# An attention layer with experts in fp32 on 8 cores: the four late probability rows of a group scaled on ScalarE, the four early ones on VectorE

## Chip, cores and metric

One Trainium2 chip, all 8 cores, each with its own program run on its own share of the queries; no core waits for another. The metric is the device time of the slowest core in microseconds (us), the median of several executions.

## The reference

Two sequences of 1024 tokens, 512 wide, go through a layer norm; the result goes through causal attention with 32 query heads of 128 in 8 groups (one key and value head for 4 query heads), and through a base projection plus a gated mixture of 8 low-rank experts. Both are added to the input.

```python
xn = _layernorm(x, axis=-1)
q = hidden_states @ Wq + bq          # 32 heads of 128; k, v: 8 heads of 128
q = _rope(q, pos); k = _rope(k, pos)
scores = jnp.einsum('bgrsd,bgtd->bgrst', qg, k) / jnp.sqrt(jnp.float32(D))
scores = jnp.where(causal[None, None, None], scores, jnp.finfo(scores.dtype).min)
probs = jax.nn.softmax(scores, axis=-1)
ctx = jnp.einsum('bgrst,bgtd->bgrsd', probs, v)
return ctx @ Wo + bo
...
x = x + _L0_attn_ref(xn, ...) + _L0_ffn_ref(xn, ...)
```

## The kernel before

A core holds one of the two sequences and every fourth of its queries: 256 queries, 1024 keys. All fp32 products are made of three products of fp32r parts: an operand is split into a high part (a copy that rounds, `..._high`, on ScalarE) and a low part (the difference, `..._low`, on VectorE when the source is in PSUM, on GpSimd when it is in SBUF), and TensorE adds high x high, high x low and low x high.

The work is done in 8 groups, g = 0 to 7, after a first stage g = -1 in which x is normalised and turned. A group takes the four query heads that share a key head. Their queries are laid out in ST = 8 **rows** t = 0 to 7: row t has 128 queries of the four heads (32 each), and sees (t + 1) x 128 keys, so a row of scores is 128 x 128 to 128 x 1024. Rows 0 to 3 are the **early** half (TC = 4), rows 4 to 7 the **late** half. For each row: `score` (TensorE, into PSUM), `highest` (VectorE, the negated maximum `row_max`), `exponentials` (ScalarE, into the SBUF tile `prob`, with the sum of the row taken along and read out by a second short instruction), `norm` (VectorE: `row_inv` = 1 / `row_sum`, then the row of `prob` scaled by it, in place). Then the probabilities are transposed on TensorE in 10 **chunks** of up to 512 columns, 3 of the early half and 7 of the late one (`turn_prob`); each chunk is split by `prob_high` and `prob_low` into `probT` and multiplied by V (`attend`). `ctx_high` and `ctx_low` split a half's result, and `project_out` multiplies it by Wo, a group later.

Beside it, a group makes the next group's work: four projections of Q and K (Q01, K0, Q23, K1) whose rotation is begun on VectorE (`cross`) and ended on GpSimd (`rotate`), and the V projection, two of 16 pieces each 24 steps. Results of projections, of V and of the transposes go through a ring of three PSUM banks in a fixed order of jobs: `take_bank` waits until the job three places earlier has been read.

The order of every engine's instructions is written out by tables: a group has 24 steps, and an entry of `NORM_AT`, `EXP_AT`, `TURN_AT` and so on is the step in which that engine issues item k of the group; an entry of 24 or more means that many steps later, in the next group. Each engine goes through the steps on its own, items of a step in the order of the calls in its block, and takes its instructions strictly in order; semaphores alone hold engines together. The scaling and what surrounds it is set by

```python
MAX_AT = (0, 1, 2, 2, 7, 11, 14, 17)
NORM_AT = (3, 6, 6, 6, 10, 15, 16, 19)
CROSS_AT = (2, 10, 14, 17)
EXP_AT = (3, 3, 3, 3, 7, 10, 16, 17)
TURN_AT = (13, 14, 16, 19, 22, 23, 25, 26, 30, 30)
CTX_HIGH_AT = (18, 33)
WO_HIGH_AT = (17, 21, 37, 40)
```

So chunk 3, the first late one, is issued in step 19 and waits on `p_normed` for all 8 rows of its group; within a step VectorE calls `cross`, `norm`, `highest`, `v_low`, `ctx_low`, `prob_low` in this order, and ScalarE `exponentials`, `v_high`, `prob_high`, `ctx_high`, `rotated_high`, `high_o` (the Wo copy).

Of the kernel before, what the change touches and what calls it, by code (L numbers as in the profile page):

```python
# [26 lines left out]
ST = S // P  # L27
XT = QT + ST
CH = 512
TC = CH // P  # L30
# [12 lines left out]
NC = len(CHUNKS)  # L43
# [21 lines left out]
OUT_AT = (36, 39, 42, 42)  # L65

MAX_AT = (0, 1, 2, 2, 7, 11, 14, 17)
NORM_AT = (3, 6, 6, 6, 10, 15, 16, 19)
CROSS_AT = (2, 10, 14, 17)
V_LOW_AT = (6, 18)  # L70
P_LOW_AT = (14, 14, 16, 21, 22, 23, 25, 28, 32, 33)
CTX_LOW_AT = (21, 35)

EXP_AT = (3, 3, 3, 3, 7, 10, 16, 17)
V_HIGH_AT = (4, 16)
P_HIGH_AT = (14, 14, 16, 19, 21, 22, 22, 27, 30, 33)
CTX_HIGH_AT = (18, 33)
# [52 lines left out]
def due(g, s, at):  # L130

    found = []
    for back in (2, 1, 0):
        for k, step in enumerate(at):
            if step == s + back * STEPS:
                found.append((g - back, k))
    return found


def first(g, s, at):  # L140
    return [k for i, k in due(g, s, at) if i == -1]


def of_group(g, s, at):
    return [i * len(at) + k for i, k in due(g, s, at) if 0 <= i < GROUPS]


def of_next(g, s, at):

    return [(i + 1) * len(at) + k for i, k in due(g, s, at) if 0 <= i < GROUPS - 1]  # L150
# [45 lines left out]
def build(nc, x, xq, wq, wk, wv, wo, bqkv, bo, wbase, bbase, wgate, bthr, badapt, tables, qtables,  # L196
# [3 lines left out]
    ACT = mybir.ActivationFunctionType  # L200
    AX = mybir.AxisListType
    ctx = ExitStack()
    with ctx:
        def sb(name, shape, dt=f32):
            return ctx.enter_context(nc.sbuf_tensor(name, shape, dt))

        def sem(name):
            return ctx.enter_context(nc.semaphore(name))
# [29 lines left out]
        row_inv = sb("row_inv", [P, ST])  # L238
# [25 lines left out]
        def bank(kind, n):  # L264
            return ring[:, place[kind, n] % RING, :]
# [28 lines left out]
        exp_done = sem("exp_done")  # L294
        inv_ready = sem("inv_ready")
        p_normed = sem("p_normed")
        p_turned = sem("p_turned")
        p_hi, p_lo = sem("p_hi"), sem("p_lo")
        pv_done = sem("pv_done")
# [18 lines left out]
        def prob_at(t):  # L318

            if t >= TC:  # L320
                return sum((u + 1) * P for u in range(TC, t))
            return sum((u + 1) * P for u in (*range(TC, ST), *range(t)))

        def prob_row(t):
            return prob[:, prob_at(t):prob_at(t) + (t + 1) * P]
# [6 lines left out]
        def blocks(c):  # L332


            half, keys = CHUNKS[c % NC]
            found, at = [], 0
            for j in keys:
                first = max(j, TC * half)
                n = (TC * half + TC - first) * P
                found.append((j, first, at, n))  # L340
                at += n
            return found, at
# [254 lines left out]
        def _(act):  # L597
            def copy(to, source):
                return act.activation(to, source, ACT.Copy)  # L599
# [38 lines left out]
            def x_norm(t):  # L638
                stage = next(n for n, of in enumerate(STAGES) if t < of.stop)
                act.wait_ge(rstd_ready, stage + 1)  # L640
                act.activation(x_row(t), x_row(t), ACT.Identity, bias=rstd[:, 3, t:t + 1],
                               scale=rstd[:, 4, t:t + 1]).then_inc(xn_ready, 1)

            def x_high(t):
                act.wait_ge(x_turned, t + 1)
                copy(x_part(t)[:, HI], turned(t).rearrange("p (k s) -> p k s", k=KT))\
                    .then_inc(x_hi, 1)
# [15 lines left out]
            def exponentials(n):  # L663
                g, t = divmod(n, ST)
                act.wait_ge(max_ready, n + 1)
                if g:
# [3 lines left out]
                act.activation(prob_row(t), score_row(t), ACT.Exp, bias=row_max[:, t:t + 1],  # L670
                               accum_out=row_sum[:, t:t + 1]).then_inc(exp_done, 1)

            def prob_high(c):
                _, n = blocks(c)
                act.wait_ge(p_turned, c + 1)
                if c >= PARTS:
                    act.wait_ge(pv_done, c - PARTS + 1)
                copy(probT[:, c % PARTS, HI, 0:n], bank("pt", c)[:, 0:n]).then_inc(p_hi, 1)
# [12 lines left out]
            for g in range(-1, GROUPS + 1):  # L691
                for s in range(STEPS):
                    for t in first(g, s, X_NORM_AT):
                        x_norm(t)
                    for t in first(g, s, X_HIGH_AT):
                        x_high(t)
                    for k in first(g, s, FIRST_HIGH_AT):
                        kind, n = FIRST_WEIGHTS[k]
                        first_high[kind](n)
                    for n in of_group(g, s, EXP_AT):  # L700
                        exponentials(n)
                    for n in first(g, s, FIRST_V_HIGH_AT) + of_next(g, s, V_HIGH_AT):
                        v_high(n)
                    for n in of_group(g, s, P_HIGH_AT):
                        prob_high(n)
                    for n in of_group(g, s, CTX_HIGH_AT):
                        ctx_high(n)
                    for n in first(g, s, FIRST_ROT_HIGH_AT) + of_next(g, s, ROT_HIGH_AT):
                        rotated_high(n)
                    for n in of_heads(g, s, WO_HIGH_AT):  # L710
                        high_o(n)
                    if not 0 <= g < GROUPS:
                        continue
                    if s == WV_HIGH_AT[0] and g % 2 == 0:
                        high_v(g // 2 + 1)
                    if s == WQ_HIGH_AT[0]:
                        high_q(2 * (g + 1) + 1)
                    if s == WQ_HIGH_AT[1] and g < GROUPS - 1:
                        high_q(2 * (g + 2))
                    if s == WK_HIGH_AT[0] and g < GROUPS - 1:  # L720
                        high_k(g + 2)
                    if g < GROUPS - 1:
                        continue
                    for n in range(2):
                        if LAST_WQ_AT[n] == s:
                            high_q(LAST_WO + n)
                    for n in range(QT):
                        if GATE_COPY_AT[n] == s:
                            act.wait_ge(gate_done, n + 1)
                            act.wait_ge(rot_lo, GROUPS * UNITS)  # L730
                            copy(gate_rows[:, n, :], bank("gate", n)[:, 0:NGATE])\
                                .then_inc(gate_copied, 1)
                    if s == GATE_EXP_AT:
                        act.wait_ge(gate_max, 1)
                        act.wait_ge(bthr_ok, 1)
                        for t in range(QT):
                            act.activation(gate[:, 0, t, :],
                                           gate_rows[:, t, E * R:E * R + E], ACT.Exp,
                                           bias=thr[:, 0, t:t + 1],
                                           accum_out=thr[:, 1, t:t + 1]).then_inc(gate_exp, 1)  # L740
                        act.activation(thr[:, 2, :], gate_rows[:, :, E * R + E], ACT.Exp,
                                       bias=bthr_wide[:, 1:2], scale=-1.0).then_inc(gate_exp, 1)
                    if s == GATED_AT:
                        act.wait_ge(gated_turned, 1)
                        copy(gated_parts[:, HI, :], bank("gturn", 0)[:, 0:QT * P])\
                            .then_inc(gated_hi, 1)

        @block.vector
        def _(dve):
# [54 lines left out]
            def norm(n):  # L804
                g, t = divmod(n, ST)
                dve.wait_ge(exp_done, n + 1)
                dve.reciprocal(row_inv[:, t:t + 1], row_sum[:, t:t + 1]).then_inc(inv_ready, 1)
                dve.wait_ge(inv_ready, n + 1)
                dve.tensor_scalar(prob_row(t), prob_row(t), row_inv[:, t:t + 1], None, ALU.mult)\  # L809
                    .then_inc(p_normed, 1)  # L810
# [60 lines left out]
            for g in range(-1, GROUPS + 1):  # L871
                for s in range(STEPS):
# [17 lines left out]
                    for n in first(g, s, FIRST_CROSS_AT) + of_next(g, s, CROSS_AT):  # L890
                        cross(n)
                    for n in of_group(g, s, NORM_AT):
                        norm(n)
# [26 lines left out]
        def _(pe):  # L920
# [86 lines left out]
            def turn_prob(c):  # L1007
                found, _ = blocks(c)
                half = CHUNKS[c % NC][0]
                pe.wait_ge(p_normed, c // NC * ST + (ST if half else TC))  # L1010
                to = take_bank("pt", c)
                for j, first, at, n in found:
                    tiles = to[:, at:at + n].rearrange("p (r t i) -> p t r i", r=RH, i=RI)
                    for t in range(first, TC * half + TC):
                        mm = pe.matmul(tiles[:, t - first, :, :],  # L1015
                                       prob_row(t)[:, j * P:(j + 1) * P],
                                       ident[:, :], is_transpose=True)
                mm.then_inc(p_turned, 1)
# [166 lines left out]
```

## Time and profile before

| | |
|---|---|
| median of 3 runs | 388.32 us (386.15 to 388.8) |
| the profiled execution | 387.32 us |
| its spans, first to last instruction | 380.9 to 384.9 us over the cores |
| busy on the slowest core, share of 384.9 us | TensorE 91%, weight loads 80%, VectorE 69%, GpSimd 53%, ScalarE 49% |
| the chain that ended last | TensorE 74%, VectorE 13%, GpSimd 4%, ScalarE 4%, DMA 3% |

A busy TensorE is pipelined and the ends of its instructions are modelled, so an instruction can begin up to some 0.2 us before the one ahead of it is shown to end. Engine names in the rows: PE is TensorE, DVE VectorE, ACT ScalarE, POOL GpSimd. All times in the rows are us from the start of core 2's span, unless ns are named.

### The profile page before, as it was taken

To read this page: it belongs to the slowest core of one execution; us is meant where nothing else is said; L and a number is where in the kernel's file an instruction comes from. 1 tells how busy PE (TensorE), PEld (TensorE's weight loads), DVE (VectorE), ACT (ScalarE), POOL (GpSimd) and SP (SyncE) were. 2 spreads that over 40 slices of the span, in tenths; PEclk is the share of its full clock that TensorE was granted. 3 is DMA by queue.
4 is the path that set the end of the run, shared out by engine and by line. 5 is a ranking of instruction groups with operands and counts; after the bars stand their busy time and mean duration, and the time that the engine had idled before them with its cause. 6 is when DMAs were issued, how large, how long until landed. Compare 5 with 4: busy or idle time off the path is not lost.

```text
span 384.4 us, 5963 instructions; the slowest of 8 cores (380.9 to 384.9 us)
## 1 busy us (share of the span) xinstructions
PE 351.4 (91%) x2176; PEld 306.2 (80%) x2176; DVE 264.4 (69%) x500; ACT 188.6 (49%) x363; POOL 206.0 (54%) x158
## 2 busy tenths in 40 slices
PE   0675799879999999999999999999999999999996
PEld 0664687769898888879888989888888898788885
DVE  2466358966787587876786778767786768865652
ACT  1545424643554554663464346555446446555450
POOL 2465845573349533883466525963296247834630
PEclk9988999989999999999999999999999999999999
DMA  6940301122102301141102310160114011361101
GB/s 179 281 175 35 106 35 61 49 84 109 30 26 78 115 2 55 56 139 54 55 8 82 106 55 2 55 193 0 56 55 137 2 56 54 101 147 57 55 0 55
DMA packets 12540, 28.84 MB, mean 75 GB/s; under 512 B 1504, under 2 KB 1632, under 8 KB 12512
## 3 DMA queue, kind: packets, MB, share of 16 engines
q1 hardware_dynamic: 12512, 28.47, 23.7%
q8 instruction: 17, 0.28, 0.3%
q14 instruction: 11, 0.09, 0.1%
HBM read 27.94 MB, written 0.52 MB: 74 GB/s over the span
## 4 chain that ended last, share of the span: by engine, by line
PE 74%; DVE 13%; POOL 4%; ACT 4%; DMA 3%; issue 2%; ACTq 0%; DVEq 0%; POOLq 0%
PE ring L933 31%; PE attended L933 11%; PE summed_out L933 11%; PE scores L933 11%; PE ring L1015 8%; DVE crossed L787 3%; DVE prob L809 2%; DVE row_max L801 2%; ACT prob L670 2%; DVE rot L784 1%; DMA wo_raw<-in_xq 1%; DMA wv_raw<-in_wv 1%; DVE stats L862 1%; PE scores L1003 1%; DVE probT L815 1%
## 5 line engine op out<-in xcount | busy, mean ns | idle before, releaser
L670 ACT ACTIVATE prob<-scores,row_max 128x128 f32<-128x128 f32 (+3 forms) x64 | 47.3, 740 | 73.1 <-DVE row_max L801 72.9
L520 POOL TENSOR_TENSOR rot<-rot,crossed 128x512 f32<-128x512 f32 x31 | 40.0, 1290 | 51.4 <-DVE crossed L787 51.4
L933 PE MATMUL scores<-kT,qT 128*128 128x512 f32 (+3 forms) x288 | 64.4, 354 | 2.2 <-ACT prob L670 2.2
L815 DVE TENSOR_TENSOR probT<-ring,probT 128x512 fp32r<-128x512 f32 (+1 forms) x80 | 49.9, 634 | 22.9 <-ACT probT L599 22.1
L933 PE MATMUL attended<-probT,v 128*128 128x512 f32 (+3 forms) x288 | 63.1, 355 | 0.3 <-DVE probT L815 0.3
L599 ACT ACTIVATE probT<-ring 128x512 fp32r<-128x512 f32 (+1 forms) x80 | 44.0, 551 | 24.3 <-PE ring L1015 19.8
L503 POOL TENSOR_TENSOR wo_parts<-wo_raw,wo_parts 128x512 fp32r<-128x512 f32 x28 | 40.1, 1432 | 29.3 <-ACT wo_parts L599 29.3
L933 PEld LDWEIGHTS scores<-kT,qT 128*128 128x128 f32 x288 | 48.2, 191 | 8.5 <-ACT prob L670 2.2
L933 PE MATMUL ring<-xnT,wk_parts 128*128 128x512 f32 x192 | 49.6, 409 | 4.2 <-DVE xnT L752 4.2
L503 POOL TENSOR_TENSOR wq_parts<-wq_raw,wq_parts 128x1024 fp32r<-128x1024 f32 x16 | 38.7, 2420 | 26.1 <-ACT wq_parts L599 26.1
L801 DVE TENSOR_REDUCE row_max<-scores 128x1 f32<-128x128 f32 (+3 forms) x64 | 47.0, 752 | 6.7 <-PE scores L1003 6.0
L933 PEld LDWEIGHTS attended<-probT,v 128*128 128x128 f32 x288 | 46.2, 190 | 5.9 <-DVE probT L815 1.4
L933 PE MATMUL ring<-xqT,wq_parts 128*128 128x256 f32 x360 | 47.9, 291 | 1.9 <-DVE xqT L752 1.5
L933 PEld LDWEIGHTS ring<-wv_parts,xnT 128*128 128x128 f32 x384 | 48.0, 190 | 2.0 <-DVE crossed L787 0.9
L933 PE MATMUL ring<-wv_parts,xnT 128*128 128x256 f32 x384 | 48.8, 283 | 0.5 <-DVE crossed L787 0.5
L933 PEld LDWEIGHTS ring<-xqT,wq_parts 128*128 128x128 f32 x360 | 46.3, 198 | 3.0 <-issue 1.9
L1015 PE MATMUL ring<-ident,prob 128*128 128x128 f32 x288 | 42.5, 280 | 5.3 <-DVE prob L809 4.8
L933 PEld LDWEIGHTS ring<-xnT,wk_parts 128*128 128x128 f32 x192 | 36.0, 194 | 13.7 <-issue 4.4
L809 DVE TENSOR_SCALAR prob<-prob,row_inv 128x128 f32<-128x128 f32 (+3 forms) x64 | 43.5, 680 | 2.3
L933 PE MATMUL summed_out<-wo_parts,ctxT 128*128 128x512 f32 x168 | 42.9, 397 | 0.0
L1015 PEld LDWEIGHTS ring<-ident,prob 128*128 128x128 f32 x288 | 33.1, 144 | 9.2 <-DVE prob L809 6.2
L525 POOL TENSOR_TENSOR qT<-rot,qT 128x512 fp32r<-128x512 f32 x16 | 23.4, 1459 | 26.9 <-ACT qT L599 26.9
(98 smaller groups left out, 423.9 us busy)
## 6 DMA issues: line engine op xcount, KB each, us to landing
wq_raw<-in_wq SPq DMA_DIRECT2D x15, 512.0 KB, 3.5
wo_raw<-in_wo SPq DMA_DIRECT2D x28, 256.0 KB, 2.7
prob<-in_x SPq DMA_DIRECT2D x4, 512.0 KB, 11.3
wk_raw<-in_wk SPq DMA_DIRECT2D x8, 256.0 KB, 3.0
wv_raw<-in_wv SPq DMA_DIRECT2D x4, 512.0 KB, 3.4
cos_sin<-in_tables SPq DMA_DIRECT2D x2, 512.0 KB, 12.8
wq_raw<-in_wbase SPq DMA_DIRECT2D x2, 512.0 KB, 5.9
wq_raw<-in_wo SPq DMA_DIRECT2D x2, 512.0 KB, 3.5
```

Of the source, the lines that this page charges most:

```text
L503: pool.tensor_tensor(parts[:, LO], raw, parts[:, HI].bitcast(f32), ALU.subtract)\
L520: pool.tensor_tensor(rot[:, u % ROT, :], rot[:, u % ROT, :], crossed_row(u), ALU.add).then_inc(rotated, 1)
L525: pool.tensor_tensor(rotated_part(u, LO), rot_row(u), rotated_part(u, HI).bitcast(f32), ALU.subtract)\
L599: return act.activation(to, source, ACT.Copy)
L670: act.activation(prob_row(t), score_row(t), ACT.Exp, bias=row_max[:, t:t + 1], accum_out=row_sum[:, t:t + 1]).then_inc(exp_done, 1)
L784: dve.scalar_tensor_tensor(rotated_to, source, bias[:, b:b + 1], table[:, 0], ALU.add, ALU.mult)
L787: last = dve.scalar_tensor_tensor(crossed_to[to:to + D // 2], source[of:of + D // 2], bias[of:of + D // 2, b:b + 1], table[of:of + D // 2, 1],
L801: dve.reduce_max(row_max[:, t:t + 1], score_row(t), AX.X, negate=True)\
L809: dve.tensor_scalar(prob_row(t), prob_row(t), row_inv[:, t:t + 1], None, ALU.mult)\
L815: dve.tensor_tensor(probT[:, c % PARTS, LO, 0:n], bank("pt", c)[:, 0:n], probT[:, c % PARTS, HI, 0:n].bitcast(f32), ALU.subtract)\
L933: mm = pe.matmul(to, lhs[a], rhs[b], start=first and n == 0, stop=last and n == 2)
L1015: mm = pe.matmul(tiles[:, t - first, :, :], prob_row(t)[:, j * P:(j + 1) * P], ident[:, :], is_transpose=True)
```

## The change

The reciprocal of every row stays on VectorE, with rows 5 and 7 moved from steps 15 and 19 to 13 and 18. The scaling of the late rows 4 to 7 goes to ScalarE, as a copy with a per-partition scale (`late_norm`), in steps 11, 15, 17 and 18, called after `prob_high` and ahead of `ctx_high`. A new semaphore `late_normed` releases the late transposes; `p_normed` now counts the early rows alone.

```diff
-NORM_AT = (3, 6, 6, 6, 10, 15, 16, 19)
+NORM_AT = (3, 6, 6, 6, 10, 13, 16, 18)
...
+LATE_NORM_AT = (11, 15, 17, 18)
...
+            def late_norm(n):
+
+                g, t = n // TC, n % TC + TC
+                act.wait_ge(inv_ready, g * ST + t + 1)
+                act.activation(prob_row(t), prob_row(t), ACT.Copy, scale=row_inv[:, t:t + 1])\
+                    .then_inc(late_normed, 1)
+
...
                     for n in of_group(g, s, P_HIGH_AT):
                         prob_high(n)
+                    for n in of_group(g, s, LATE_NORM_AT):
+                        late_norm(n)
                     for n in of_group(g, s, CTX_HIGH_AT):
                         ctx_high(n)
...
             def norm(n):
                 g, t = divmod(n, ST)
                 dve.wait_ge(exp_done, n + 1)
+                if t >= TC and g:
+                    dve.wait_ge(late_normed, (g - 1) * TC + t - TC + 1)
                 dve.reciprocal(row_inv[:, t:t + 1], row_sum[:, t:t + 1]).then_inc(inv_ready, 1)
+                if t >= TC:
+                    return
                 dve.wait_ge(inv_ready, n + 1)
...
-                pe.wait_ge(p_normed, c // NC * ST + (ST if half else TC))
+                if half:
+                    pe.wait_ge(late_normed, (c // NC + 1) * TC)
+                else:
+                    pe.wait_ge(p_normed, (c // NC + 1) * TC)
```

On ScalarE, in group 1 from the exponential of row 6 (896 columns) to the context copy of the early half (`ctxT`), the queue before is this; in brackets stand the semaphores that an instruction waits for:

```order
L670 ACTIVATE prob,row_sum<-scores,row_max 128x896 [waits p_turned,max_ready]
L599 ACTIVATE v<-ring 128x512 [waits pv_done,v_done]
L599 ACTIVATE probT<-ring 128x384 [waits pv_done,p_turned]
L599 ACTIVATE wo_parts<-wo_raw 128x512 [waits out_done,wo_in1]
L599 ACTIVATE wk_parts<-wk_raw 128x512 [waits proj_done,wk_in]
L670 ACTIVATE prob,row_sum<-scores,row_max 128x1024 [waits p_turned,max_ready]
L599 ACTIVATE wo_parts<-wo_raw 128x512 [waits out_done,wo_in0]
L685 ACTIVATE ctxT<-attended,bias 128x512 [waits out_done,pv_done]
```

The same place on ScalarE in the changed kernel:

```order
L672 ACTIVATE prob,row_sum<-scores,row_max 128x896 [waits p_turned,max_ready]
L601 ACTIVATE v<-ring 128x512 [waits pv_done,v_done]
L601 ACTIVATE probT<-ring 128x384 [waits pv_done,p_turned]
L601 ACTIVATE wo_parts<-wo_raw 128x512 [waits out_done,wo_in1]
L601 ACTIVATE wk_parts<-wk_raw 128x512 [waits proj_done,wk_in]
L672 ACTIVATE prob,row_sum<-scores,row_max 128x1024 [waits p_turned,max_ready]
L679 ACTIVATE prob<-prob,row_inv 128x896 [waits inv_ready]
L601 ACTIVATE wo_parts<-wo_raw 128x512 [waits out_done,wo_in0]
L679 ACTIVATE prob<-prob,row_inv 128x1024 [waits inv_ready]
L694 ACTIVATE ctxT<-attended,bias 128x512 [waits out_done,pv_done]
```

The copies of rows 6 and 7 stand behind the exponential of row 7, with the Wo copy between them, and ahead of the context copy.

On VectorE, in group 0 from the crossing of K0 to the maximum of row 6, the queue before is this (`rot` and `crossed` are the two halves of a crossing):

```order
L784 SCALAR_TENSOR_TENSOR rot<-ring,bias,cos_sin 128x512 [waits rotated,rot_lo,proj_done]
L787 SCALAR_TENSOR_TENSOR crossed<-ring,bias,cos_sin 64x512 x2
L807 RECIPROCAL row_inv<-row_sum 128x1 [waits exp_done]
L809 TENSOR_SCALAR prob<-prob,row_inv 128x640 [waits inv_ready]
L801 TENSOR_REDUCE row_max<-scores 128x1 [waits scored]
L784 SCALAR_TENSOR_TENSOR rot<-ring,bias,cos_sin_q 128x8x32 [waits rotated,rot_lo,proj_done]
L787 SCALAR_TENSOR_TENSOR crossed<-ring,bias,cos_sin_q 64x8x32 x2
L784 SCALAR_TENSOR_TENSOR rot<-ring,bias,cos_sin_q 128x8x32
L787 SCALAR_TENSOR_TENSOR crossed<-ring,bias,cos_sin_q 64x8x32 x2
L801 TENSOR_REDUCE row_max<-scores 128x1 [waits scored]
```

The same place on VectorE in the changed kernel:

```order
L795 SCALAR_TENSOR_TENSOR rot<-ring,bias,cos_sin 128x512 [waits rotated,rot_lo,proj_done]
L798 SCALAR_TENSOR_TENSOR crossed<-ring,bias,cos_sin 64x512 x2
L820 RECIPROCAL row_inv<-row_sum 128x1 [waits exp_done]
L812 TENSOR_REDUCE row_max<-scores 128x1 [waits scored]
L820 RECIPROCAL row_inv<-row_sum 128x1 [waits exp_done]
L795 SCALAR_TENSOR_TENSOR rot<-ring,bias,cos_sin_q 128x8x32 [waits rotated,rot_lo,proj_done]
L798 SCALAR_TENSOR_TENSOR crossed<-ring,bias,cos_sin_q 64x8x32 x2
L795 SCALAR_TENSOR_TENSOR rot<-ring,bias,cos_sin_q 128x8x32
L798 SCALAR_TENSOR_TENSOR crossed<-ring,bias,cos_sin_q 64x8x32 x2
L812 TENSOR_REDUCE row_max<-scores 128x1 [waits scored]
```

The scaling of row 4 is gone from between its reciprocal and the maximum of row 5, and the reciprocal of row 5 now stands ahead of the crossing of Q23. TensorE's order is the same in both kernels; only the semaphore of the late transposes is another.

## Rows read from the trace of the kernel before

**Rows 1.** Spans and mean granted TensorE clock of the cores, core 2.
```profile
core 2: 384.9 us, clock 0.987
```

**Rows 2.** Busy time by stretch, around group 3: us, then busy us (instructions).
```profile
178.00:219.00 41.00, 40.84 (x262) 36.04 (x261) 30.38 (x57) 20.60 (x41) 22.00 (x15) 1.00 0.19 59
```

**Rows 3.** TensorE's waits: who for whom, us in total, times, longest.
```profile
PE ring L1015 <- DVE prob L809: 4.8, 4, 2.5
```

**Rows 4.** Timeline of TensorE: start, length, engine, operation, [idle before <- releaser].
```profile
70.63 1.51 PE L933 MATMUL scores<-kT,qT 128*128 128x512 f32 x6 [1.41 <-ACT prob L670]
...
84.58 2.80 PE L1015 MATMUL ring<-ident,prob 128*128 128x128 f32 x12 [2.50 <-DVE prob L809]
...
168.71 1.53 PE L1015 MATMUL ring<-ident,prob 128*128 128x128 f32 x12 [0.77 <-DVE prob L809]
...
170.91 0.60 PE L1015 MATMUL ring<-ident,prob 128*128 128x128 f32 x4
...
209.32 1.48 PE L1015 MATMUL ring<-ident,prob 128*128 128x128 f32 x12
...
211.79 0.63 PE L1015 MATMUL ring<-ident,prob 128*128 128x128 f32 x4 [0.16 <-DVE probT L815]
```

**Rows 5.** Timeline of ScalarE after the exponential of row 7, groups 0, 2, 3.
```profile
83.34 0.19 ACT L670 ACTIVATION_READ_ACCUMULATOR prob<-scores,row_max 128x1 f32 x1
83.43 0.62 ACT L599 ACTIVATE wo_parts<-wo_raw 128x512 fp32r<-128x512 f32 x1
83.95 0.68 ACT L685 ACTIVATE ctxT<-attended,bias 128x512 fp32r<-128x512 f32 x1
...
166.42 0.19 ACT L670 ACTIVATION_READ_ACCUMULATOR prob<-scores,row_max 128x1 f32 x1
...
207.96 0.19 ACT L670 ACTIVATION_READ_ACCUMULATOR prob<-scores,row_max 128x1 f32 x1
```

**Rows 6.** Timeline of VectorE: scalings in groups 0 and 2, and group 3.
```profile
67.20 1.49 DVE L809 TENSOR_SCALAR prob<-prob,row_inv 128x640 f32<-128x640 f32 x1
...
166.84 1.81 DVE L809 TENSOR_SCALAR prob<-prob,row_inv 128x1024 f32<-128x1024 f32 x1
...
203.37 0.75 DVE L784 SCALAR_TENSOR_TENSOR rot<-ring,bias,cos_sin 128x512 f32<-128x512 f32 x1 [1.52 <-PE ring L933]
...
205.68 1.23 DVE L801 TENSOR_REDUCE row_max<-scores 128x1 f32<-128x1024 f32 x1
...
208.38 0.75 DVE L809 TENSOR_SCALAR prob<-prob,row_inv 128x1024 f32<-128x1024 f32 x1
```

**Rows 7.** Groups of ScalarE by shape: xcount | busy us, mean ns | idle before.
```profile
L599 ACT ACTIVATE wq_parts<-wq_raw 128x1024 fp32r<-128x1024 f32 x16 | 16.9, 1054 | 6.2 <-DMA wq_raw<-in_wq 5.9 <-DMA wq_raw<-in_wo 0.4
...
L670 ACT ACTIVATE prob<-scores,row_max 128x1024 f32<-128x1024 f32 x8 | 8.9, 1116 | 17.6 <-DVE row_max L801 17.6
L670 ACT ACTIVATE prob<-scores,row_max 128x896 f32<-128x896 f32 x8 | 8.0, 994 | 0.3 <-DVE row_max L801 0.3
...
L641 ACT ACTIVATE prob<-prob,rstd 128x512 f32<-128x512 f32 x8 | 6.1, 804 | 9.1 <-POOL rstd L552 9.1
```

**Rows 8.** Timelines in group 0: VectorE's crossing of Q23, TensorE's V projection.
```profile
71.45 0.98 DVE L787 SCALAR_TENSOR_TENSOR crossed<-ring,bias,cos_sin_q 64x256 f32<-64x256 f32 x2
...
72.49 3.14 PE L933 MATMUL ring<-wv_parts,xnT 128*128 128x256 f32 x24
```

**Rows 9.** Timelines in group 7: ScalarE's accumulator read, TensorE's late transposes.
```profile
364.58 0.19 ACT L670 ACTIVATION_READ_ACCUMULATOR prob<-scores,row_max 128x1 f32 x1
...
367.18 0.60 PE L1015 MATMUL ring<-ident,prob 128*128 128x128 f32 x4
```

**Rows 10.** TensorE by stretch in group 0: us, busy us, granted clock, DMA.
```profile
84.50:86.00 1.50, 1.43 (x7) 0.54 0.45 172
...
88.00:89.00 1.00, 1.00 (x10) 0.98 0.91 373
```

**Rows 11.** Timeline of GpSimd in group 2, beside the scaling at 166.84.
```profile
168.07 1.72 POOL L503 TENSOR_TENSOR wo_parts<-wo_raw,wo_parts 128x512 fp32r<-128x512 f32 x1
```

More of the change, by code:

```diff
@@ L296, in build @@
         p_normed = sem("p_normed")
+        late_normed = sem("late_normed")
         p_turned = sem("p_turned")
```

## The prediction

> **What bounds the kernel now.** I read the spans of the cores first: core 2 is the slowest of the profiled execution, 384.9 us, at a granted clock of 0.987 [rows 1]. The execution itself took 387.32 us, so 2.4 us lie outside the span; the median of the three runs is 388.32, 1.0 more. Then the table of busy time by stretch: in 41 us around group 3, TensorE is busy 40.84 us, VectorE 30.38, ScalarE 20.60 [rows 2]. A group is bound by TensorE alone, and moving work between two engines with slack can only matter through TensorE's waits. The list of waits says which of them the scaling makes: four, 4.8 us together, the longest 2.50 [rows 3].
>
> The timeline of TensorE shows where they are [rows 4]: always at the first late transpose, chunk 3 of a group, which wants all four late rows scaled. Group 0 waits 2.50 us there (it has no output projection to fill the gap), group 2 waits 0.77, and groups 4 and 6 repeat group 2 with 0.76. Groups 1, 3 and 5 (group 3 is shown) start it without a wait, but wait 0.16 at the next transposes. One more wait, 1.41 us in group 0 at 70.63, is for an exponential that stood behind a scaling on VectorE. What releases the late transposes is a fixed chain: VectorE crosses the second half of K, having waited 1.52 us for TensorE's projection, takes the maximum of row 7, ScalarE does its exponential, VectorE the reciprocal and the scaling [rows 5, 6].
>
> **What the change moves.** It takes 32 scalings off VectorE and puts 32 copies on ScalarE, both in-order queues. The lengths of single scalings vary (0.75 and 1.81 us for the same 1024 columns [rows 6]), but VectorE is not the bound, so only their places count. Rows 4 and 5 of a group find ScalarE with time to spare, and I cost them at nothing; the cover is ScalarE's idle half [rows 2], and without it they would delay the exponentials of rows 5 and 6, which TensorE needs only several us later.
>
> **The term that decides: rows 6 and 7.** On ScalarE's queue the copy of row 6 stands behind the exponential of row 7, although its reciprocal is done long before; then comes the Wo copy of the same step, then the copy of row 7. So between the end of that exponential and the transposes there are now two copies and a Wo copy, where there was one scaling.
>
> What a copy costs: a plain 1024-column copy out of SBUF takes 1.054 us [rows 7]. One with a scale from a column is not in the trace. The normalisation of x, 512 columns with a scale and a bias column, takes 0.804 [rows 7] against 0.62 for a plain copy of 512 [rows 5], so 0.09 for each column operand. I take 1.145 us for row 7. The exponentials of 1024 and 896 columns differ by 0.12 [rows 7], so row 6 takes 1.02. An instruction gives its engine free about 0.1 us before its end (the Wo copy of 0.62 is followed after 0.52 [rows 5]): 0.92 for row 6 and 0.52 for Wo. The first starts 0.09 after the accumulator read [rows 5], and TensorE starts 0.06 after its releaser's end (168.65 to 168.71 [rows 4, 6]). From the accumulator read of row 7 to the transposes: 0.09 + 0.92 + 0.52 + 1.145 + 0.06 = 2.74 us.
>
> - Group 2 (and 4, 6): 166.42 + 2.74 = 169.16 instead of 168.71: 0.45 us later, three times 1.35.
> - Group 3 (and 1, 5): 207.96 + 2.74 = 210.70 instead of 209.32, 1.38 later. Of that 0.27 comes back: chunk 6 stood 2.47 us after chunk 3 there, since the context copy on ScalarE held VectorE's low parts up, and 2.20 in group 2. The context copy is pushed back with the rest, and I make the low part of chunk 3 ready 0.2 us before 210.70 + 2.20. So 1.11, three times 3.33.
> - Group 0: 83.34 + 2.74 = 86.08 instead of 84.58. The 1.41 us wait of group 0 does go: without the 1.49 us scaling of row 4 the maximum of row 5 starts at 67.2. But the reciprocal of row 5 has moved to step 13, ahead of the crossing of Q23, and waits there for the exponential of row 5, which ends near 69.2 (TensorE's 70.63 less 1.41 and the hop). The crossing then starts at 69.4 and ends at 72.34 instead of 72.43, and the V projection, whose bank it frees, starts at 72.40 instead of 72.49 [rows 8]. The wait changes its place, and 0.09 is gained: 85.99, which is 1.41 later.
> - Group 7: 364.58 + 0.09 + 0.92 + 1.145 + 0.06, with no Wo copy between, is 366.80, before TensorE comes to these transposes at 367.18 [rows 9]. Nothing; the cover is the expert product ahead of them, and 0.4 us of it are left.
>
> Sum: 1.35 + 3.33 + 1.41 = 6.1 us. With no price for the column operand (0.09 less on both copies) it is 0.18 less in seven groups, 4.8; with twice that price, as the normalisation pays for two operands, 7.35. Nothing else pays VectorE's relief out: the maximum of row 7 stands behind a crossing that waits for TensorE before and after.
>
> **The clock.** Group 0's wait of 2.50 us is followed in core 2 by a granted clock of 0.54 from 84.5, back to 0.98 by 88 [rows 10]: the level of 1.2 GHz in place of 2.4, about 3.4 us at half speed, some 1.7 lost. The twelve transposes show it: 2.80 us against 1.53 in group 2 [rows 4]. The wait becomes 4.0 us. Between nothing left to lose (1.7 back) and the same loss once more (1.7), I take 0.8, nearer to more, since the idle before it grows. The other waits become about 1.1 to 1.2 us, below the 1.41 at 70.63 that is followed by normal speed (1.51 us for six matmuls [rows 4]); they cost no clock.
>
> 6.1 + 0.8 = 6.9 us: 394.2 on the profiled execution, 395.2 on the median. I give 394.8.
>
> **A rule against it.** With the scaling of 1024 columns at 0.75 us on VectorE and a copy at about 1.1 on ScalarE [rows 6, 7], the change of engine alone would cost 0.4 in groups 0, 1, 3 and 5 and give 0.67 in the three where the scaling took 1.81: almost nothing in sum. It is the place in the queue that gives the 6.1. The Trainium skill, page "ScalarE: Activation LUTs", section "Rules for kernel authors", says to put multiplications on VectorE and not on ScalarE. By that rule alone the sum would be about -0.4 us; by the queue it is 6.1.
>
> **The rivals.**
> - *No change.* The 1.81 us scaling of group 2 ran beside GpSimd instructions, one of which took 1.72 [rows 11], and the same scaling took 0.75 in group 3. If the late scalings leave VectorE, that collision goes; if the copies were then no later than an undisturbed scaling, the three even waits of 0.77 would vanish: -2.3, 385.0 to 386.0, or with half of my stalls about 388. The Trainium skill, page "SBUF — State Buffer", section "Who interferes with whom", names the port pair that VectorE and GpSimd share; the two rows agree with it. Against: what takes the scaling's place ends later still. 0.08.
> - *Faster.* VectorE, relieved, delivers row 7 so early that every wait goes: 2.50 + 0.77 + 0.76 + 0.76 + 1.41 = 6.2 us, 381.1 to 382.1. For it: VectorE is busy 30.4 us of 41 [rows 2]. Against: it idled 1.52 us right before the crossing that row 7 stands behind [rows 6]. It decides from where the exponential of row 7 starts 1.4 us nearer to TensorE's projection. 0.04.
> - *Much slower.* Six waits of over 1 us among dense work each draw the low clock as in group 0: 6 x 1.7 = 10 us more, 405. Against: the 1.41 and 0.77 us waits of before did not. 0.07.
>
> **How the numbers follow.** Forecast 0.81. Its bounds: 4.8 - 1.7 = 3.1 on the profiled 387.3 gives 390.4; 7.35 + 1.7 = 9.05 on the median gives 397.4. The range, 390 to 398, holds this case and little of the rivals. About 1% is what a measurement of this kernel tells from no change, 3.9 us here; the low end of the forecast is inside it, with about 0.03. So faster 0.04, same 0.11 (0.08 + 0.03), slower 0.85.
>
> **What would show it.** In the profile after: every group but the last waits at the first late transpose, about 1.0 to 1.2 us, 4.0 in group 0, released by ScalarE's copy; copies of about 1.02 and 1.14 us after the exponential of row 7; the wait at 70.63 gone and one of 1.3 before the V projection of group 0; no new wait in group 7. I am wrong if the copy of row 6 runs before that exponential, if the copies take far less than 1 us, or if the granted clock falls in the middle groups.

## The result, and the profile after

The changed kernel takes 394.67 us, median of 6 runs (394.02 to 395.56), against 387.6 for the kernel before, median of 6 (386.15 to 388.8): a ratio of 1.0177 [1.0155, 1.0199], 1.8% slower. The profiled execution took 394.3 us, and core 6 was the slowest, with a span 7.5 us longer than that of [rows 1]. All ratios here, of the experiments too, leave out runs in which one half of the chip was disturbed by a lower clock.

```profile
core 6: 392.4 us, clock 0.987
```

Of the page after, the busy times: us, share of the span, instructions.

```profile
PE 351.9 (90%) x2176; PEld 306.5 (78%) x2176; DVE 234.7 (60%) x468; ACT 214.3 (55%) x395; POOL 198.9 (51%) x158
```

VectorE has gone from 69% to 60%, ScalarE from 49% to 55%, and the kernel is slower: none of these shares tells it. The list of TensorE's waits does (us in total, times, longest). Its first row answers to [rows 3], with seven waits in place of four and 11.3 us in place of 4.8. The second is a wait of 0.45 in group 7 and one of 0.82 that was there before; the third is the V projection of group 0.

```profile
PE ring L1033 <- ACT prob L679: 11.3, 7, 4.0
...
PE scores L948 <- ACT prob L672: 1.3, 2, 0.8
PE ring L948 <- DVE crossed L798: 1.2, 1, 1.2
```

The timeline of TensorE has them in their places, against [rows 4, 8, 9]: the scores of group 0 that waited 1.41 us start without a wait; then the V projection, the first late transposes of group 0, a stretch of group 3, and group 7.

```profile
69.38 1.49 PE L948 MATMUL scores<-kT,qT 128*128 128x512 f32 x6
...
72.50 3.14 PE L948 MATMUL ring<-wv_parts,xnT 128*128 128x256 f32 x24 [1.23 <-DVE crossed L798]
...
86.09 2.82 PE L1033 MATMUL ring<-ident,prob 128*128 128x128 f32 x12 [4.00 <-ACT prob L679]
...
204.30 0.49 PE L1033 MATMUL ring<-ident,prob 128*128 128x128 f32 x3
...
214.91 1.53 PE L1033 MATMUL ring<-ident,prob 128*128 128x128 f32 x12 [1.22 <-ACT prob L679]
...
217.11 0.61 PE L1033 MATMUL ring<-ident,prob 128*128 128x128 f32 x4
...
222.41 0.61 PE L1033 MATMUL ring<-ident,prob 128*128 128x128 f32 x4
...
367.89 1.66 PE L948 MATMUL scores<-kT,qT 128*128 128x512 f32 x6 [0.45 <-ACT prob L672]
...
374.87 0.60 PE L1033 MATMUL ring<-ident,prob 128*128 128x128 f32 x4
```

Groups 1, 2, 4, 5 and 6 repeat the wait of 1.22 us of group 3. ScalarE's timeline in group 3 shows what it waits for, against [rows 5]:

```profile
212.17 0.19 ACT L672 ACTIVATION_READ_ACCUMULATOR prob<-scores,row_max 128x1 f32 x1
212.26 1.03 ACT L679 ACTIVATE prob<-prob,row_inv 128x896 f32<-128x896 f32 x1
213.19 0.62 ACT L601 ACTIVATE wo_parts<-wo_raw 128x512 fp32r<-128x512 f32 x1
213.71 1.14 ACT L679 ACTIVATE prob<-prob,row_inv 128x1024 f32<-128x1024 f32 x1
```

From the accumulator read of row 7 at 212.17 to the transposes at 214.91 there are 2.74 us: the copy of row 6, the Wo copy, the copy of row 7. There is no gap between them; the queue itself is the wait.

**A stage to compare by.** In each group I take the time from the last early transposes (chunk 2, x3 at 204.30 above) to the first late ones (chunks 3 to 5, x12 at 214.91), from there to chunk 6 (x4 at 217.11), and on to chunk 7 (x4 at 222.41). Their sum is one number per group that also holds idle time too short for the list of waits. The table is worked out from such starts, in groups 1 to 5, where the sums of one kind of group agree within 0.15 us; the experiments' rows belong to the next section.

| kernel | to the late transposes | to chunk 6 | to chunk 7 | sum |
|---|---|---|---|---|
| before, groups 1, 3, 5 | 9.23 | 2.48 | 5.33 | 17.04 |
| before, groups 2, 4 | 10.15 | 2.20 | 5.30 | 17.65 |
| after | 10.61 | 2.20 | 5.30 | 18.11 |
| row 6 ahead | 9.84 | 2.20 | 5.30 | 17.34 |
| Wo behind | 10.08 | 2.57 | 5.32 | 17.97 |
| both | 9.50 | 2.57 | 5.31 | 17.38 |
| Wo behind chunk 3 | 9.50 | 2.20 | 5.66 | 17.36 |
| row 7 on VectorE, groups 1, 3, 5 | 9.23 | 2.48 | 5.32 | 17.03 |
| row 7 on VectorE, groups 2, 4 | 9.51 | 2.19 | 5.32 | 17.02 |
| rows 6 and 7 on VectorE, groups 2, 4 | 9.88 | 2.17 | 5.30 | 17.35 |

So the change costs 1.07 us in an odd group and 0.46 in an even one.

### The profile page after: what moved, and what is told of

Same layout as the page of the kernel before. It is cut to its first block, busy times and chain, and to the rows that moved or that the text cites. A ratio compares the mean times of both kernels' runs of the same rounds, so it can differ in the third digit from the quotient of the medians.

```text
span 392.4 us, 5991 instructions; the slowest of 8 cores (388.6 to 392.4 us)
## 1 busy us (share of the span) xinstructions
PE 351.9 (90%) x2176; PEld 306.5 (78%) x2176; DVE 234.7 (60%) x468; ACT 214.3 (55%) x395; POOL 198.9 (51%) x158
## 4 chain that ended last, share of the span: by engine, by line
PE 69%; DVE 13%; ACT 7%; POOL 4%; issue 3%; DMA 3%; DVEq 0%; ACTq 0%; POOLq 0%
PE ring L948 31%; PE scores L948 10%; PE attended L948 10%; PE summed_out L948 8%; PE ring L1033 8%; DVE crossed L798 4%; DVE row_max L812 3%; ACT prob L672 3%; DVE rot L795 2%; ACT prob L679 2%; DMA wo_raw<-in_xq 1%; DMA wv_raw<-in_wv 1%; ACT wo_parts L601 1%; PE scores L1018 1%; DVE stats L877 1%
## 5 line engine op out<-in xcount | busy, mean ns | idle before, releaser
L505 POOL TENSOR_TENSOR wo_parts<-wo_raw,wo_parts 128x512 fp32r<-128x512 f32 x28 | 36.1, 1291 | 41.1 <-ACT wo_parts L601 41.1
L1033 PE MATMUL ring<-ident,prob 128*128 128x128 f32 x288 | 43.0, 283 | 11.3 <-ACT prob L679 11.3
L948 PE MATMUL ring<-xnT,wk_parts 128*128 128x512 f32 x192 | 48.1, 399 | 3.8 <-DVE xnT L763 3.8
L948 PEld LDWEIGHTS ring<-xnT,wk_parts 128*128 128x128 f32 x192 | 34.8, 188 | 13.1 <-issue 4.1
L527 POOL TENSOR_TENSOR qT<-rot,qT 128x512 fp32r<-128x512 f32 x16 | 20.7, 1297 | 26.9 <-ACT qT L601 26.9
L948 PEld LDWEIGHTS summed_out<-wo_parts,ctxT 128*128 128x128 f32 x168 | 30.1, 189 | 5.4
```

Source lines behind the costliest of these rows:

```text
L505: pool.tensor_tensor(parts[:, LO], raw, parts[:, HI].bitcast(f32), ALU.subtract)\
L527: pool.tensor_tensor(rotated_part(u, LO), rot_row(u), rotated_part(u, HI).bitcast(f32), ALU.subtract)\
L948: mm = pe.matmul(to, lhs[a], rhs[b], start=first and n == 0, stop=last and n == 2)
L1033: mm = pe.matmul(tiles[:, t - first, :, :], prob_row(t)[:, j * P:(j + 1) * P], ident[:, :], is_transpose=True)
```

## Experiments

The theory after the result: the loss is the **place** of two copies in ScalarE's queue (row 6 and Wo ahead of row 7). Its rivals: the **engine** (a copy on ScalarE is dearer than a scaling on VectorE, wherever it stands), the **reciprocals** that were moved on VectorE, and the **clock**. Each edit below is made on the changed kernel.

**Row 6 ahead.** Row 6's copy is issued before row 7's exponential.

```diff
-LATE_NORM_AT = (11, 15, 17, 18)
+LATE_NORM_AT = (11, 15, 16, 18)
```

> The copy of row 6 one step earlier, ahead of the exponential of row 7. Queue theory (the place on ScalarE costs, not the engine): its 0.93 us leaves the chain, TensorE's wait at the late transposes falls from 1.22 to about 0.3 us and from 4.00 to about 3.1 in group 0, seven times 0.93 = 6.5 us off 394.7: 388.2 (387 to 389.5). Engine theory (a copy on ScalarE is longer than a scaling on VectorE, wherever it stands): no change, 393 to 395.5. Clock theory (most of the loss is the low clock after group 0's wait): at most 1 to 3 us off, 392 to 394.

Measured: 388.17 us, 1.0031 [1.0013, 1.0049] against the kernel before. The wait falls from 1.22 to 0.47 us in six groups, and in group 0 from 4.00 to 3.07.

```profile
85.22 2.82 PE L1033 MATMUL ring<-ident,prob 128*128 128x128 f32 x12 [3.07 <-ACT prob L679]
...
210.25 1.53 PE L1033 MATMUL ring<-ident,prob 128*128 128x128 f32 x12 [0.47 <-ACT prob L679]
```

All 32 copies are still on ScalarE, and 1.5 of the 1.8% are gone; the engine theory allowed for no change, the clock theory for 392 us at best. I had 0.3 for the wait; in place of 0.09 the Wo copy starts 0.25 us after the accumulator read there.

**Wo behind.** The other half: row 7's copy is issued ahead of the Wo copy.

```diff
-LATE_NORM_AT = (11, 15, 17, 18)
+LATE_NORM_AT = (11, 15, 17, 17)
```

> The copy of row 7 right behind that of row 6, both still behind the exponential of row 7, the Wo copy behind them. Queue theory: only the Wo copy's 0.52 us leaves the chain: waits of 0.70 us instead of 1.22, 3.5 in group 0, 3.6 us off: 391.0 (390 to 392). Engine theory: 393 to 395.5. Clock theory: 393 to 394.5.

Measured: 392.6 us, 1.0147 [1.012, 1.0174], above the range expected. The wait at the late transposes is 0.70, as expected, but a new one stands at chunk 6, in six groups:

```profile
213.20 1.53 PE L1033 MATMUL ring<-ident,prob 128*128 128x128 f32 x12 [0.70 <-ACT prob L679]
...
215.77 0.63 PE L1033 MATMUL ring<-ident,prob 128*128 128x128 f32 x4 [0.20 <-DVE probT L830]
```

The Wo copy now delays the context copy and the high part of chunk 3, on which VectorE's low part waits: 0.52 gained, 0.37 given back (2.57 for 2.20 in the table).

**Both.**

```diff
-LATE_NORM_AT = (11, 15, 17, 18)
+LATE_NORM_AT = (11, 15, 16, 17)
```

> The copy of row 6 ahead of the exponential of row 7, that of row 7 directly behind it, the Wo copy last. All four copies stay on ScalarE. Queue theory: the copy of row 7 starts when its reciprocal is done, 1.13 us earlier than now; waits of about 0.1 us in groups 1 to 6 and 2.9 in group 0; 7 x 1.13 = 7.9 off: 386.8 (385.8 to 388.5), no slower than the kernel before. Engine theory: 393 to 395.5. Clock theory: 392 to 394.

Measured: 387.72 us, 1.0024 [1.0009, 1.0039]. The first late transposes of groups 1 to 6 show no wait. ScalarE's timeline in group 3, and TensorE's:

```profile
208.85 0.19 ACT L672 ACTIVATION_READ_ACCUMULATOR prob<-scores,row_max 128x1 f32 x1
209.27 1.15 ACT L679 ACTIVATE prob<-prob,row_inv 128x1024 f32<-128x1024 f32 x1 [0.23 <-DVE row_inv L820]
```

```profile
210.47 1.53 PE L1033 MATMUL ring<-ident,prob 128*128 128x128 f32 x12
...
213.04 0.63 PE L1033 MATMUL ring<-ident,prob 128*128 128x128 f32 x4 [0.20 <-DVE probT L830]
```

That no wait is listed doesn't mean that nothing holds TensorE: it starts 0.05 us after the copy's end (209.27 + 1.15), and the stage has 9.50 where a free one has 9.23. Chunk 6 again waits 0.20. The engine theory (time near that of after) is refuted as the cause of the loss; what is left for the engine comes below.

**Reciprocals back** to their steps of before:

```diff
-NORM_AT = (3, 6, 6, 6, 10, 13, 16, 18)
+NORM_AT = (3, 6, 6, 6, 10, 15, 16, 19)
```

> Only the reciprocals of rows 5 and 7 back in their old steps 15 and 19; the copies stay where the change put them. Queue theory: the chain at the late transposes is the same (waits of 1.22 us stay); in group 0 the crossing of Q23 no longer waits for the exponential of row 5, so the wait of 1.23 us before the V projection falls to about 0.8: 394.3 (393.5 to 395). A rival, that VectorE's queue is held up by these reciprocals and this is what costs: 388 to 390.

Measured: 395.06 us, 1.0217 [1.0192, 1.0241], just above the range expected. The V projection's wait falls from 1.23 to 0.83, the 1.22 stay, and the 0.45 of group 7 becomes 1.99, which I had not expected: row 5's copy waits for its later reciprocal, ahead of row 6's exponential. The rival is refuted.

```profile
363.90 0.49 ACT L601 ACTIVATE probT<-ring 128x384 fp32r<-128x384 f32 x1 [1.04 <-PE ring L1033]
365.83 0.93 ACT L679 ACTIVATE prob<-prob,row_inv 128x768 f32<-128x768 f32 x1 [1.43 <-DVE row_inv L820]
366.67 0.99 ACT L672 ACTIVATE prob<-scores,row_max 128x896 f32<-128x896 f32 x1
```

**Row 5 later**, on top of both: its reciprocal in step 15, its copy in step 16, behind row 6's exponential.

```diff
-NORM_AT = (3, 6, 6, 6, 10, 13, 16, 18)
+NORM_AT = (3, 6, 6, 6, 10, 15, 16, 18)
...
-LATE_NORM_AT = (11, 15, 17, 18)
+LATE_NORM_AT = (11, 16, 16, 17)
```

> The third run's kernel (387.7), with the copy of row 5 moved behind the exponential of row 6 and the reciprocal of row 5 back in step 15. Queue theory: the wait of 0.45 us in group 7 (scores of row 7 for the exponential of row 6) goes, and the one of 1.2 us before group 0's V projection falls to 0.8: 0.85 us off, 386.9 (386 to 387.6). Engine theory (copies on ScalarE cost wherever they stand) has no change: 387.7.

Measured: 1.0016 [1.0002, 1.003]. Group 7's wait is gone, the V projection's is 0.88 us, and chunk 6's 0.2 stays. The 0.85 us expected of it can't be told from the ratios, as this interval and that of both edits overlap.

**Wo one step later**, on top of that, to take chunk 6's wait away:

```diff
-WO_HIGH_AT = (17, 21, 37, 40)
+WO_HIGH_AT = (18, 21, 37, 40)
```

> The kernel beside it with the Wo copy of step 17 put behind the context copy. Queue theory: the context copy starts 0.5 us earlier, VectorE's low parts follow it, and the wait of 0.20 us at chunk 6 goes in six groups: 1.2 us off again, 385.7 (384.8 to 386.6), faster than the kernel before by 0.2 to 0.5%. If chunk 6 waits for something else, 386.9.

Measured: 1.0013 [0.9997, 1.0029], a miss: the wait stays at 0.18 to 0.19. ScalarE's timeline says why. The Wo copy passed the context copy, not the high part of chunk 3:

```profile
209.09 0.69 ACT L694 ACTIVATE ctxT<-attended,bias 128x512 fp32r<-128x512 f32 x1
209.68 0.62 ACT L601 ACTIVATE wo_parts<-wo_raw 128x512 fp32r<-128x512 f32 x1
210.20 0.59 ACT L601 ACTIVATE probT<-ring 128x512 fp32r<-128x512 f32 x1
```

**Wo behind chunk 3.** The same with `WO_HIGH_AT = (19, 21, 37, 40)`, behind that high part.

> All four late rows on ScalarE, row 7's copy directly behind its exponential, and the Wo copy behind the high part of chunk 3 (step 19) instead of ahead of it. The wait of 0.2 us at chunk 6 stayed when the Wo copy went behind the context copy alone; if the high part of chunk 3 sets it, it now goes: 1.2 us off, ratio to the kernel before 0.9985 (0.9965 to 1.0005). If the context copy or VectorE sets it, 1.0015.

Measured: 387.21 us, 1.0003 [0.9989, 1.0017]. All waits at chunk 6 are gone, yet the sum of the stage is 17.36, as with both edits: the 0.37 has moved behind chunk 6, into the product of the probabilities with V, which takes 1.98 us, against 1.63 with both edits.

```profile
211.77 0.63 PE L1033 MATMUL ring<-ident,prob 128*128 128x128 f32 x4
212.15 1.98 PE L948 MATMUL attended<-probT,v 128*128 128x512 f32 x6
```

VectorE's low part of the next chunk waits there for ScalarE's high part, which now stands behind the Wo copy:

```profile
212.42 0.69 DVE L830 TENSOR_TENSOR probT<-ring,probT 128x512 fp32r<-128x512 f32 x1 [0.80 <-ACT probT L601]
```

So three orders of the same copies give 17.34 to 17.38, and none tried gives less. This third of a microsecond above 17.03 is what is left for the engine: with both edits row 7's copy starts 0.42 us after the accumulator read (208.85 to 209.27), as the scaling does before (207.96 to 208.38 [rows 5, 6]), and takes 1.15 us in place of 0.75. The next run, which gives row 7 back to VectorE, bears on it; other orders were not tried.

**Row 7 on VectorE.** Rows 4 to 6 stay on ScalarE, row 7 is scaled on VectorE as before; the transposes wait for both.

```diff
-NORM_AT = (3, 6, 6, 6, 10, 13, 16, 18)
+NORM_AT = (3, 6, 6, 6, 10, 13, 16, 19)
...
-LATE_NORM_AT = (11, 15, 17, 18)
+LATE_NORM_AT = (11, 15, 16)
+ON_ACT = len(LATE_NORM_AT)
+ON_DVE = TC - ON_ACT
...
-                    pe.wait_ge(late_normed, (c // NC + 1) * TC)
-                else:
-                    pe.wait_ge(p_normed, (c // NC + 1) * TC)
+                    pe.wait_ge(late_normed, (c // NC + 1) * ON_ACT)
+                pe.wait_ge(p_normed, c // NC * (TC + ON_DVE) + (TC + ON_DVE if half else TC))
```

> Rows 4, 5 and 6 on ScalarE (row 6 ahead of the exponential of row 7), row 7 scaled on VectorE in step 19 as in the kernel before. Queue theory: behind the exponential of row 7 stands what stood there before; no wait in groups 1, 3, 5, at most 0.8 in 2, 4, 6; with group 7's 0.45 us, 387 (386 to 388). Engine theory, by columns (2304 of 3328 on ScalarE): 4.9 us over the kernel before, 391.8.

Measured: 384.6 us (two runs), 0.9941 [0.9919, 0.9962], faster than the kernel before; I had expected no change. The waits of 0.77 in the even groups are gone, and the sum of the stage is 17.02 to 17.03 in groups of both kinds. In group 2 of core 1, VectorE's scaling of row 7, and on GpSimd an earlier low part (`qT`) and the rotation (`rot`) that runs beside the scaling:

```profile
166.19 1.12 DVE L826 TENSOR_SCALAR prob<-prob,row_inv 128x1024 f32<-128x1024 f32 x1
```

```profile
158.23 1.30 POOL L529 TENSOR_TENSOR qT<-rot,qT 128x512 fp32r<-128x512 f32 x1
...
165.47 1.29 POOL L524 TENSOR_TENSOR rot<-rot,crossed 128x512 f32<-128x512 f32 x1
```

The same two in the kernel before, whose scaling beside them took 1.81 us [rows 6]:

```profile
159.19 1.68 POOL L525 TENSOR_TENSOR qT<-rot,qT 128x512 fp32r<-128x512 f32 x1
...
166.82 1.28 POOL L520 TENSOR_TENSOR rot<-rot,crossed 128x512 f32<-128x512 f32 x1
```

Before, GpSimd is held up (1.68 for 1.30) and reaches the rotation just as row 7's scaling starts. Without the scalings of rows 4 to 6 on VectorE it reaches it 0.7 us sooner in the scaling's time, and the scaling takes 1.12 us.

**Rows 6 and 7 on VectorE**, only 4 and 5 on ScalarE: the same edit with `LATE_NORM_AT = (11, 15)`.

> Rows 4 and 5 alone on ScalarE, rows 6 and 7 scaled on VectorE in steps 16 and 19. It tests the term that was put at nothing: 387 (386 to 388), no different from the kernel before but for group 7's 0.45 us. Engine theory, by columns (1408 of 3328): 3.0 us over the kernel before, 389.9.

Measured: 386.25 us, 0.9994 [0.9981, 1.0008]. The 1.68 us on GpSimd is back, row 7's scaling takes 1.50 in group 2, and even groups wait 0.50. So both have a share in the collision: the sum of the even groups goes from 17.65 to 17.35 with rows 4 and 5 on ScalarE, and to 17.02 with row 6 there too. Before, a still earlier low part on GpSimd was longer too, beside row 5's scaling (157.34 to 158.09); before, and here:

```profile
157.63 1.60 POOL L503 TENSOR_TENSOR wo_parts<-wo_raw,wo_parts 128x512 fp32r<-128x512 f32 x1
```

```profile
157.07 1.28 POOL L507 TENSOR_TENSOR wo_parts<-wo_raw,wo_parts 128x512 fp32r<-128x512 f32 x1
```

Rows 4 and 5 on ScalarE give 0.3 us in three groups and cost 0.45 in group 7, less than the ratio can tell.

**Row 7 on VectorE, row 5 later.** Rows 4 to 6 on ScalarE, without group 7's wait: `NORM_AT = (3, 6, 6, 6, 10, 15, 16, 19)`, `LATE_NORM_AT = (11, 16, 16)`.

> Rows 4 to 6 on ScalarE, row 7 on VectorE, as in the run that came out 0.6% faster than the kernel before, with the copy of row 5 behind the exponential of row 6 and the reciprocal of row 5 in step 15. Queue theory: the 0.45 us of group 7 and 0.4 us at group 0's V projection go, everything else stays: another 0.85 us, a ratio of 0.992 to the kernel before (0.990 to 0.994). If those waits only cover later ones, 0.994.

Measured: 384.46 us against 386.82 of the kernel before, 0.9936 [0.992, 0.9952]: 0.6% faster than before, the best of all. Core 2 in group 3 is as fast as the odd groups of before, and its even groups now have the same sum, 17.03:

```profile
198.59 0.49 PE L1034 MATMUL ring<-ident,prob 128*128 128x128 f32 x3
...
207.81 1.48 PE L1034 MATMUL ring<-ident,prob 128*128 128x128 f32 x12
...
210.29 0.63 PE L1034 MATMUL ring<-ident,prob 128*128 128x128 f32 x4 [0.17 <-DVE probT L832]
...
215.62 0.61 PE L1034 MATMUL ring<-ident,prob 128*128 128x128 f32 x4
```

Against the version with row 5 one step earlier it takes 0.45 us off in group 7 and 0.35 at the V projection (1.22 to 0.87); the two ratios can't tell that, as their intervals overlap.

## Why the prediction was right, and where it missed

It said 394.8, measured were 394.67, and the mechanism is the one it named; three of its steps missed by some tenths, in both directions. That the total fits to 0.13 us is luck: the terms come to 0.5 us more than forecast, and 394.8 stood between two starting points a microsecond apart.

- **The 2.74 us chain** came out at 2.74, copies of 1.03 and 1.14 us included (1.02 and 1.145 forecast), and removing its two parts brought the 1.8% down to 0.2% (1.0024).
- **Groups 2, 4, 6**: 0.45 forecast, 0.46 measured each. **Groups 1, 3, 5**: 1.11 net of the 0.27 that comes back; 1.07 measured. Chunk 6 followed after 2.20, as said.
- **Group 0**: the 4.00 us wait as forecast, but its end is 1.20 later, not 1.41, once the two traces are lined up by the scores of row 4 (at 60.54 before and 60.85 after). The step that failed is "0.09 is gained": the V projection started 0.30 earlier. On the time scale of before the reciprocal of row 5 starts at 69.05 and the crossing at 69.16, where I had 69.2 and 69.4.
- **The clock**: 0.8 forecast, 1.16 measured on core 6. From the late transposes of group 0 to those of group 1 the changed kernel takes 2.54 us more (44.81 for 42.27); 1.38 of that is the stage of group 1 ahead of its transposes (10.61 for 9.23), and I put the other 1.16 to the clock: half speed lasts 2.5 us longer (last section), which is worth 1.25. That this came near 0.8 is luck: after the same wait of 4.00 us, on four other cores of the same execution, half speed lasted no longer than before.
- **"Rows 4 and 5 cost nothing"** failed in group 7: row 5's copy (0.93 us) stands ahead of row 6's exponential there, and row 7's scores waited 0.45 us for the bank it frees. I had checked the late transposes of group 7, which did not wait, and not the scores before them.
- **Sum**: 1.20 + 3 x 1.07 + 3 x 0.46 + 1.16 + 0.41 = 7.36 us, with 0.41 for group 7 as it shows in the difference of the two traces; 6.9 forecast, 7.5 between the two spans, 7.07 between the medians.
- **"Nothing else pays VectorE's relief out"** held for this kernel and was too strong as a reason. The waits by the no-change rival's collision do go when rows 4 to 6 leave VectorE, though row 7's scaling still takes 1.12 us in place of 0.75; in the changed kernel, as that rival's counter-argument had it, what took the scaling's place ended later still. Where row 7 stays on VectorE, the relief pays 0.6%.
- **The rule weighed** against the queue, multiplications on VectorE and not on ScalarE (the Trainium skill, "ScalarE: Activation LUTs", "Rules for kernel authors"): the engine alone was to give about -0.4 us in sum, and the kernel with the queue mended gives 1.0003 [0.9989, 1.0017], -0.4 to 0.7 us. Neither faster nor slower can be told of all four rows together; with row 7 back on VectorE it is 0.9936 [0.992, 0.9952].
- **The much slower rival** is out: the groups that waited 1.22 us ran at full clock on core 6, and no core went to 0.50 there. But the sign that I had named for it, a clock that falls in the middle groups, did show on cores 0 to 3: 0.81 for some 4 to 7 us at a time, on core 2 for instance from 165 to 169, ahead of the late transposes at 169.87, whose wait was 0.67 in place of 1.22. These cores had a mean of 0.965 to 0.976, against 0.987 on core 6, and spans that were no longer, 389.7 to 391.4 us. Why the clock fell there is open.

## What to carry to other kernels

Before work is moved to an engine with idle time, read what stands in that engine's queue between the last input of the moved step and whoever waits for it: here two copies that could have stood elsewhere cost 1.5 of 1.8%, on an engine busy 55%. Check every consumer on that queue in the first and the last stage too, where the usual cover is missing. If several pieces are to be moved, keep the last one, the one on the path, where its result came soonest, and move those that collide with another engine.

## What the hardware did that I had not expected

**A scaling ends with GpSimd's instruction.** Row 7's scaling of 1024 columns took 0.75 us alone, and 1.81, 1.50 and 1.12 beside GpSimd's rotation in the kernel before, with rows 6 and 7 on VectorE, and with row 7 there. In all three it ended 0.55 to 0.56 us after the rotation did (168.10 to 168.65, 167.22 to 167.78, 166.76 to 167.31): the row shows one long scaling, and what is above 0.75 us of it, up to 1.06, I take for standing still. GpSimd's times are rough, three cases agree. The rows of the run with rows 6 and 7 on VectorE:

```profile
166.28 1.50 DVE L826 TENSOR_SCALAR prob<-prob,row_inv 128x1024 f32<-128x1024 f32 x1
```

```profile
165.92 1.30 POOL L524 TENSOR_TENSOR rot<-rot,crossed 128x512 f32<-128x512 f32 x1
```

The Trainium skill, page "SBUF — State Buffer", section "Who interferes with whom", has VectorE, in a two-port mode, and GpSimd contend for a shared port pair: whoever issues first holds it for the whole instruction, while the other waits. The three ends agree with it; which mode the scaling ran in, no row shows.

**The clock after a wait.** After the 4.00 us wait in group 0 the granted clock stood at 0.50 (1.2 GHz) from 86 to 92 us on core 6 (us, busy us and count of TensorE, weight loads, VectorE, ScalarE, GpSimd, then the clock, DMA share and GB/s), where 2.5 us before were followed by a clock that was back by 88 [rows 10]. The 1.22 us waits were followed by 1.00 on this core.

```profile
86.00:88.00 2.00, 1.91 (x9) 1.92 (x10) 0.88 (x2) 1.37 (x4) 0.34 (x1) 0.50 0.32 52
...
90.00:92.00 2.00, 2.00 (x10) 1.71 (x10) 1.16 (x4) 0.00 (x0) 2.00 (x3) 0.50 0.18 27
92.00:94.00 2.00, 2.00 (x14) 1.82 (x13) 0.69 (x1) 1.40 (x5) 1.21 (x1) 0.99 0.28 104
...
210.00:218.00 8.00, 6.78 (x46) 5.84 (x45) 4.00 (x6) 6.67 (x11) 2.70 (x3) 1.00 0.35 102
```

So on this core, after 1.5 us more of waiting, the half clock lasted 2.5 us longer: 86.09 to 92, against 84.58 to 88. But the length of the wait does not settle it. All eight cores of the changed kernel waited 4.00 us; the half clock lasted some 7 us on cores 0, 2, 4 and 6, the end of the wait included, and some 3.5 us on cores 1, 3, 5 and 7. All eight cores of the kernel before waited 2.50 us, and on cores 0, 1 and 7 the clock stayed at 1.00. Chunk 6 on core 6 and the same on core 7 after, then the first late transposes on core 0 before, which took 1.53 us in place of 2.80:

```profile
90.25 1.06 PE L1033 MATMUL ring<-ident,prob 128*128 128x128 f32 x4
```

```profile
83.79 2.82 PE L1033 MATMUL ring<-ident,prob 128*128 128x128 f32 x12 [4.00 <-ACT prob L679]
...
87.47 0.61 PE L1033 MATMUL ring<-ident,prob 128*128 128x128 f32 x4
```

```profile
82.62 1.53 PE L1015 MATMUL ring<-ident,prob 128*128 128x128 f32 x12 [2.50 <-DVE prob L809]
```

What decides between these cases is open.
